# Spreading a top-2 expert choice over more steps of an attention pipeline, and moving three other pieces by a step

## The chip, the cores and the metric

The kernel runs on one core of a Trainium2 chip. The metric is the device time of one execution in microseconds, the median of several.

## The reference

One transformer layer on x of shape 32 x 256 x 128: attention with 16 heads and a causal mask, a residual and a layer norm, then a mixture of 8 experts of which each token uses 2, a residual and a layer norm.

```python
x = L0_attn_x
x = _layernorm(x + _L0_attn_ref(x, Q, K, V, W), axis=-1)
x = _layernorm(x + _L0_ffn_ref(x, Wg, W1, W3, W2), axis=-1)
...
logits = x_flat @ Wg
probs = jax.nn.softmax(logits, axis=-1)
top_w, top_idx = jax.lax.top_k(probs, K)
top_w = top_w / jnp.sum(top_w, axis=-1, keepdims=True)
```

## The kernel before, in words

The attention phase, the expert phase and the final phase run one after the other. The change lies in the attention phase only.

That phase works in **steps**. One step treats one pair of heads of one batch, so a batch of 256 tokens takes NP = 8 steps and a trip takes 16 steps (two batches). There are 16 trips. Trip 0 is written out, trips 1 to 14 are a hardware loop whose body is 16 steps, and trip 15 with a drain of 16 more steps is written out again. The step's number within the trip is k, from 0 to 15; its number within the batch is hp, from 0 to 7.

Each engine has its own instruction stream, written in one fixed order, and the engines meet through semaphores. Nothing reorders it. In a step k the engines do, for pair n:

- TensorE (`step` under `block.tensor`): it waits for `qk_ready`, then `aux`, which is whatever small matrix work the step has (logits, a value chunk, the prefix matmuls or a transposition of x1), then scores(n) into psS, the transpositions of the scaled probabilities of pair n-2, the projection of queries and keys of pair n+1 into psT, and the values of pair n-3. In steps with hp = 3 it ends with `mix`, 16 matmuls with the output weights for the batch before (they stand as 32 in the trace).
- VectorE: the second reciprocal of pair n-1 (L546), with hp = 4 the `residual` (L563), the four masked maxima of scores(n) (L589), the copies of transposed probabilities (L553), with hp = 4 the `moments` of the layer norm (L569, L573), and last of all the routing work of the step.
- ScalarE: `y_copy` (L468), `aux_copy` (a value chunk, the logits or the prefix sums out of psT), half of the exponentials of pair n (L496), `qk_copy` of pair n+1 (L447), the other half of the exponentials, and in one step the exponential of the gate gap (`egap`, L513).
- GpSimd: the scaling of the probabilities (L386), parts of the layer norm (L424 to L428, L406), and the slot scatters (L375), indirect DMAs that it issues itself.

psT is one bank that four kinds of work share: whatever `aux` puts there must be copied out before the projection of the next pair may use it.

The **route** of a trip's tokens is done in steps 8 to 15 of the next trip (`has_route`): choose the first expert, choose the second, the gate weights (`gates`), prefix sums of the choices on TensorE, places (`assign`, which needs the prefix sums), and 8 slot scatters. The last route is in the drain. `linker` makes each VectorE instruction of the route wait for the one ahead of it.

The numbers that place all of this are in the head of the function:

```python
CHOOSE, GATES, ASSIGN, SCATTER = NP, NP + 2, NP + 3, NP + 4
V_AT = {1: 0, 2: 1, 4: 2, 5: 3}
```

`V_AT` says in which hp which of a batch's four value chunks (L783 to L785, three matmuls and a copy L460) is computed.

Of the kernel before, what the change touches and what calls it, by code (L numbers as in the profile page):

```python
# [30 lines left out]
def attention_phase(nc, ctx, keep, xT, x, wq, wk, wv, wz, wg, w1, w3, w2, x1_dram, slot_list):  # L31
# [14 lines left out]
    NP = H // 2  # L46
    CHOOSE, GATES, ASSIGN, SCATTER = NP, NP + 2, NP + 3, NP + 4
    VC = 4
    V_AT = {1: 0, 2: 1, 4: 2, 5: 3}
# [42 lines left out]
    lg = sb("lg", [P, GROUPS // 2, E])  # L92
# [3 lines left out]
    lg2 = sb("lg2", [P, GROUPS // 2, E])  # L96
# [230 lines left out]
    def _(pool):  # L327
# [69 lines left out]
        def step(at):  # L397
# [16 lines left out]
            if at.k % (2 * NP) >= SCATTER and at.has_route(at.k % (2 * NP)):  # L414
                for g in range(2):
                    scatter(at.trip(), (at.k % (2 * NP) - SCATTER) * 2 + g)
# [21 lines left out]
    def _(act):  # L438
# [61 lines left out]
        def step(at):  # L500
# [9 lines left out]
            if at.has_route(GATES):  # L510
                act.wait_ge(gap_ready, at.trip() + 1)
                wait(act, entry_ready, at.trip())
                nc.scalar.activation(egap[:], gap[:], ACT.Exp).then_inc(egap_ready, 1)  # L513
# [17 lines left out]
    def _(dve):  # L531
# [44 lines left out]
        def step(at):  # L576
# [22 lines left out]
            if at.has_route(CHOOSE):  # L599
                choose_first(at.trip())  # L600
            if at.has_route(CHOOSE + 1):
                choose_second(at.trip())
            if at.has_route(GATES):
                gates(at.trip())
            if at.has_route(ASSIGN):
                assign(at.trip())
# [13 lines left out]
        def first_of(link, values, c):  # L620
            link(nc.vector.tensor_reduce(top[:, c], values[:], AX.X, ALU.max))
            link(nc.vector.tensor_tensor(eq[:], values[:], top[:, c].unsqueeze(2).to_broadcast([P, T4, E]), ALU.is_equal))
            link(nc.vector.tensor_tensor(lg2[:] if c else eq[:], eq[:], desc[:], ALU.mult))
            link(nc.vector.tensor_reduce(rank[:], (lg2 if c else eq)[:], AX.X, ALU.max))
            link(nc.vector.tensor_tensor(onehot[:, :, c], (lg2 if c else eq)[:],
                                         rank[:].unsqueeze(2).to_broadcast([P, T4, E]), ALU.is_equal))

        def choose_first(t):
            link, n = linker(t, 0)
            dve.wait_ge(lg_ready, t * 2 + 2)  # L630
            wait(dve, place_ready, t)
            first_of(link, lg, 0)
# [3 lines left out]
        def choose_second(t):  # L636
            link, n = linker(t, 6)
            first_of(link, lg2, 1)
# [595 lines left out]
```

## Time and profile before

| | |
|---|---|
| median of 3 runs | 1685.1 us (1680.33 to 1691.27) |
| the profiled execution's own time | 1680.64 us |
| its span | 1678.9 us |
| TensorE busy | 1500.8 us, 89% |
| GpSimd busy | 1044.8 us, 62% |
| ScalarE busy | 1013.7 us, 60% |
| VectorE busy | 949.8 us, 57% |
| mean granted TensorE clock | 0.96 |

The busy share of TensorE is a sum over matmuls whose ends are modelled, so it does not say that TensorE is the bound. What sets a step's length is seen from the distance between two instructions that every step has once, such as L447, and from what each engine waits for in between.

### The profile page before, as it was taken

What the parts mean: (1) busy time and instruction counts of PE and PEld (TensorE: products, weight loads), DVE (VectorE), ACT (ScalarE), POOL (GpSimd) and SP (SyncE); (2) the same over time, 40 slices, a digit from 0 to 9 for tenths busy, and PEclk for the clock granted to TensorE, in tenths of its full rate; (3) what the DMA queues carried; (4) which work ended last, traced back from release to release, by engine and by line L of the source; (5) the groups of instructions that cost most, each with busy time, mean ns of one, the idle gap of its engine ahead of it and who ended that gap; (6) DMA issues with size and microseconds to landing.
All of it is one profiled execution on the core that took longest, in us unless ns stands there. A gap on an engine that the chain in (4) does not pass through costs nothing. (4 is left out here: it accounts for less than half of the span.)

```text
span 1678.9 us, 43450 instructions
## 1 busy us (share of the span) xinstructions
PE 1500.8 (89%) x11448; PEld 1218.8 (73%) x11448; DVE 949.8 (57%) x4025; ACT 1013.7 (60%) x3446; POOL 1044.8 (62%) x1672
## 2 busy tenths in 40 slices
PE   6999999999999999999999999999199999999930
PEld 4777777777777777777777777776188888888830
DVE  4666667667576766667566665756333333333327
ACT  5766666666566666666666665665056666666626
POOL 6856475665657666465665646566366666666637
PEclk9999999999999999999999999999689999999975
DMA  7100000000000000000000000000022241111134
GB/s 217 33 11 11 10 10 19 10 10 10 10 10 20 10 10 10 10 10 16 13 10 10 10 10 10 10 14 5 6 48 49 50 148 49 48 47 49 45 126 186
DMA packets 67620, 58.38 MB, mean 35 GB/s; under 512 B 30736, under 2 KB 56464, under 8 KB 67472
## 3 DMA queue, kind: packets, MB, share of 16 engines
q1 hardware_dynamic: 53136, 33.79, 7.1%
q0 software_dynamic: 13184, 18.85, 4.1%
q10 hardware_dynamic: 1152, 4.19, 0.6%
q14 instruction: 106, 0.87, 0.3%
q8 instruction: 42, 0.69, 0.2%
HBM read 38.49 MB, written 18.30 MB: 34 GB/s over the span
## 5 line engine op out<-in xcount | busy, mean ns | idle before, releaser
L386 POOL TENSOR_TENSOR p_sb<-p_sb,rinv 128x256 f32<-128x256 f32 (+1 forms) x1024 | 492.5, 506 | 402.2 <-DVE rinv L546 401.5
L496 ACT ACTIVATE p_sb<-psS,nmax 128x256 f32<-128x256 f32 (+1 forms) x1024 | 423.0, 424 | 306.1 <-DVE nmax L589 304.3
L589 DVE CUSTOM_DVE_ANT_0 psS<-psS,mask 128x256 f32<-128x256 f32 (+1 forms) x1024 | 336.1, 391 | 136.1 <-PE psS L734 130.9
L553 DVE COPY pT_sb<-psPT 128x384 f32<-128x384 f32 x512 | 283.9, 554 | 9.2 <-PE psPT L745 4.8
L734 PE MATMUL psS<-qk_sb 64*128 64x256 f32 (+1 forms) x2048 | 239.9, 353 | 13.5 <-ACT qk_sb L447 13.5
L734 PEld LDWEIGHTS psS<-qk_sb 64*128 64x128 f32 x2048 | 182.4, 188 | 87.7 <-issue 39.0
L745 PE MATMUL psPT<-ident,p_sb 128*128 128x128 f32 x1536 | 231.6, 286 | 6.3 <-POOL p_sb L386 6.0
L766 PE MATMUL psYZ<-pT_sb,v_sb 128*64 128x256 f32 (+1 forms) x2048 | 225.0, 341 | 0.5 <-ACT yT_sb L468 0.5
L496 ACT ACTIVATION_READ_ACCUMULATOR p_sb<-psS,nmax 128x1 f32 x1024 | 212.7, 208 | 0.0
L745 PEld LDWEIGHTS psPT<-ident,p_sb 128*128 128x128 f32 x1536 | 165.4, 142 | 42.4 <-issue 5.7
L946 POOL DMA_INDIRECT y<-y_sb,slots x136 | 133.5, 981 | 89.9 <-ACT y_sb L972 86.1
L766 PEld LDWEIGHTS psYZ<-pT_sb,v_sb 128*64 128x64 f32 x2048 | 125.1, 137 | 73.7 <-issue 2.8
L996 DVE TENSOR_TENSOR xg_lo<-psXT,xg_hi 128x128 fp32r<-128x128 f32 x136 | 39.7, 292 | 244.3 <-ACT xg_hi L962 244.3
L546 DVE RECIPROCAL rinv<-rsum 128x2 f32<-128x2 f32 x512 | 84.9, 166 | 143.4 <-ACT p_sb L496 85.5
L468 ACT ACTIVATE yT_sb<-psYZ 128x256 f32<-128x256 f32 x256 | 102.5, 401 | 95.8 <-PE psYZ L775 87.4
L940 POOL DMA_INDIRECT xg<-x,slots x136 | 130.7, 961 | 47.6 <-issue 42.7
L447 ACT ACTIVATE qk_sb<-psT 128x512 f32<-128x512 f32 x256 | 152.0, 594 | 9.1 <-PE psT L722 9.1
L375 POOL DMA_INDIRECT slot_list<-entry,slot_u x128 | 127.7, 997 | 39.4 <-issue 29.4
L589 DVE DVE_READ_ACCUMULATOR2_ANT nmax<- 128x1 f32 x1024 | 145.5, 142 | 0.0
L1040 PE MATMUL psYO<-f,hidT_sb 128*128 x1088 | 143.8, 275 | 1.5 <-ACT hidT_sb L977 1.5
L1040 PEld LDWEIGHTS psYO<-f,hidT_sb 128*128 128x128 f32 x1088 | 132.1, 192 | 14.5 <-issue 1.9
L775 PE MATMUL psYZ<-wz_sb,yT_sb 128*128 128x128 f32 x1024 | 122.8, 279 | 0.5 <-ACT yT_sb L468 0.5
(140 smaller groups left out, 2715.8 us busy)
## 6 DMA issues: line engine op xcount, KB each, us to landing
xT_raw<-in_xT SPq DMA_DIRECT2D x32, 128.0 KB, 2.2
x_res<-in_x SPq DMA_DIRECT2D x32, 128.0 KB, 2.3
w_raw<-in_w SPq DMA_DIRECT2D x16, 256.0 KB, 5.7
x<-x_cur SPq DMA_DIRECT2D x32, 128.0 KB, 1.9
x_all<-x SPq DMA_DIRECT2D x4, 1024.0 KB, 10.9
ya<-y SPq DMA_DIRECT2D x8, 512.0 KB, 5.0
yb<-y SPq DMA_DIRECT2D x8, 512.0 KB, 5.9
out<-o ACTq DMA_DIRECT2D x8, 512.0 KB, 2.7
```

The lines of the kernel that those rows point to most:

```text
L375: nc.gpsimd.indirect_dma_start(out=slot_list, out_offset=bass.IndirectOffsetOnAxis(ap=slot_u[:, g:g + 1], axis=0), in_=entry[:, g], in_off ...
L386: last = nc.gpsimd.tensor_tensor(p[:, h, o:o + w], p[:, h, o:o + w], rinv[j][:, h, c:c + 1].to_broadcast([P, w]), ALU.mult)
L447: nc.scalar.activation(qk_sb[at.par(off)][:], T[:], ACT.Copy).then_inc(qk_ready, 1)
L496: nc.scalar.activation(p_sb[at.par(0, PB)][:, h * PH + o:h * PH + o + w], S[j][:, h * BANK + o:h * BANK + o + w], ACT.Exp, bias=nmax[j][:, ...
L553: nc.vector.tensor_copy(pT_sb[at.par(off)][:, h * PH:h * PH + PH], PT[:, h * BANK:h * BANK + PH]).then_inc(pT_evac, 1)
L589: nc.vector.tensor_tensor_reduce(out=s_ap, in0=s_ap, in1=mask[:, 2 * P - w:], scale=1.0, scalar=3.0e38, op0=ALU.add, op1=ALU.min, accum_ou ...
L734: last = nc.tensor.matmul(S[j][:, h * BANK + o:h * BANK + o + w], qk_sb[j][rows, q0:q0 + P], qk_sb[j][rows, C:C + w], start=True, stop=True)
L745: last = nc.tensor.transpose(PT[:, h * BANK + oT:h * BANK + oT + P], p[:, h * PH + o:h * PH + o + P], ident[:])
L766: last = nc.tensor.matmul(Y[h * HD:h * HD + HD, t * P:C], v_sb[jb][:, t, cols], keys, start=(t == 0), stop=(t == TC - 1))
L940: nc.gpsimd.indirect_dma_start(out=xg[t % XR][:], out_offset=None, in_=x1.rearrange("b c d -> (b c) d"), in_offset=bass.IndirectOffsetOnAx ...
L946: nc.gpsimd.indirect_dma_start(out=y, out_offset=bass.IndirectOffsetOnAxis(ap=entry[:, t, 1:2], axis=0), in_=y_sb[t % YR][:], in_offset=No ...
L1040: last = nc.tensor.matmul(YO[:, 0:D], hidT_sb[t % 2][:, a * P:a * P + P], w[:, a * D:a * D + D], start=(a == 0), stop=(a == A - 1))
```

## The change

The choice is cut into four pieces, each in a step of its own (8, 9, 10, 11 of the trip): `rank_first` for the first expert (top, equal, times rank), `pick_first` (rank, one-hot, blanked logits), `rank_first` for the second, `pick_second` (rank, one-hot, the sums of both and the gap). The instructions are the same. The prefix matmuls with their copy move from step 11 to step 12. `gates`, which stood alone in step 10, and the exponential of the gap move to step 12, where `assign` now follows them. In both batches of a trip the value chunks 2 and 3 move from hp 4 and 5 to hp 5 and 6. The scatters, two in each of steps 12 to 15, become three, three and two in steps 13 to 15.

```diff
-    CHOOSE, GATES, ASSIGN, SCATTER = NP, NP + 2, NP + 3, NP + 4
+    CHOOSE, ASSIGN, SCATTER = NP, NP + 4, NP + 5
     VC = 4
-    V_AT = {1: 0, 2: 1, 4: 2, 5: 3}
+    V_AT = {1: 0, 2: 1, 5: 2, 6: 3}
+    SCATTERS = [(0, 3), (3, 6), (6, 8)]
...
-                for g in range(2):
-                    scatter(at.trip(), (at.k % (2 * NP) - SCATTER) * 2 + g)
+                for g in range(*SCATTERS[at.k % (2 * NP) - SCATTER]):
+                    scatter(at.trip(), g)
...
-            if at.has_route(GATES):
+            if at.has_route(ASSIGN):
                 act.wait_ge(gap_ready, at.trip() + 1)
...
             if at.has_route(CHOOSE):
-                choose_first(at.trip())
+                rank_first(at.trip(), lg, 0)
             if at.has_route(CHOOSE + 1):
-                choose_second(at.trip())
-            if at.has_route(GATES):
+                pick_first(at.trip())
+            if at.has_route(CHOOSE + 2):
+                rank_first(at.trip(), lg2, 1)
+            if at.has_route(CHOOSE + 3):
+                pick_second(at.trip())
+            if at.has_route(ASSIGN):
                 gates(at.trip())
-            if at.has_route(ASSIGN):
                 assign(at.trip())
```

VectorE at the end of the step in which `assign` stands, before (step 11, ahead of the second reciprocal L546 and the `residual` L563 of step 12). `place` are the places, `count` the running counts of the experts.

```order
L553 COPY pT_sb<-psPT 128x384
L659 TENSOR_TENSOR place<-counts_sb,count 128x64
L617 REGISTER_ALU
L660 TENSOR_TENSOR place<-place,onehot 128x64
L617 REGISTER_ALU
L661 TENSOR_TENSOR count<-count,counts_sb 128x8
L662 TENSOR_REDUCE slot_f<-place 128x8
L663 CAST slot_u<-slot_f 128x8
L544 REGISTER_ALU
L546 RECIPROCAL rinv<-rsum 128x2
```

The same engine at the end of step 12 in the changed kernel, whose line numbers are 1 to 9 higher. What follows there is the reciprocal L547 and the maxima L590 of step 13.

```order
L554 COPY pT_sb<-psPT 128x384
L570 BN_STATS stats<-r_sb 128x6 x2
L574 BN_AGGR mv<-stats 128x2 x2
L658 TENSOR_SCALAR egap<-egap 128x4
L621 REGISTER_ALU
L660 RECIPROCAL entry<-egap 128x4
L621 REGISTER_ALU
L661 TENSOR_TENSOR entry<-entry,egap 128x4
L668 TENSOR_TENSOR place<-counts_sb,count 128x64
L621 REGISTER_ALU
L669 TENSOR_TENSOR place<-place,onehot 128x64
L621 REGISTER_ALU
```

`gates` and `assign` have moved behind the moments of step 12, and stand ahead of the maxima of step 13; the mix of step 11 is no longer beside `assign`.

TensorE from the mix to the scores of the next step (steps 11 and 12, and the same in steps 3 and 4), before:

```order
L775 MATMUL psYZ<-wz_sb,yT_sb 128x128 x16
L783 MATMUL psT<-wv_hi,xT_hi 128x512
L784 MATMUL psT<-wv_hi,xT_lo 128x512
L785 MATMUL psT<-wv_lo,xT_hi 128x512
L734 MATMUL psS<-qk_sb 128x256 x2
```

The same place in the changed kernel, here of steps 3 and 4:

```order
L784 MATMUL psYZ<-wz_sb,yT_sb 128x128 x16
L743 MATMUL psS<-qk_sb 128x256 x2
L743 MATMUL psS<-qk_sb 128x128 x2
L754 MATMUL psPT<-ident,p_sb 128x128 x6
L729 MATMUL psT<-xT_hi,wq_hi 128x256
```

The value chunk behind the mix is gone; it now stands ahead of the scores two steps on. In steps 11 and 12 the six small prefix matmuls take its place.

## Rows read from the trace of the kernel before

**Rows 1.** The timeline of ScalarE, L447 only: start, duration, the instruction, idle before it

```profile
600.03 0.60 ACT L447 ACTIVATE qk_sb<-psT 128x512 f32<-128x512 f32 x1
607.68 0.59 ACT L447 ACTIVATE qk_sb<-psT 128x512 f32<-128x512 f32 x1
611.87 0.59 ACT L447 ACTIVATE qk_sb<-psT 128x512 f32<-128x512 f32 x1
615.33 0.59 ACT L447 ACTIVATE qk_sb<-psT 128x512 f32<-128x512 f32 x1
...
631.27 0.60 ACT L447 ACTIVATE qk_sb<-psT 128x512 f32<-128x512 f32 x1
635.28 0.59 ACT L447 ACTIVATE qk_sb<-psT 128x512 f32<-128x512 f32 x1
642.45 0.59 ACT L447 ACTIVATE qk_sb<-psT 128x512 f32<-128x512 f32 x1
...
653.78 0.59 ACT L447 ACTIVATE qk_sb<-psT 128x512 f32<-128x512 f32 x1
660.48 0.59 ACT L447 ACTIVATE qk_sb<-psT 128x512 f32<-128x512 f32 x1
```

**Rows 2.** The timeline of TensorE, from the mix to the next scores

```profile
600.57 3.84 PE L775 MATMUL psYZ<-wz_sb,yT_sb 128*128 128x128 f32 x32
604.16 0.48 PE L783 MATMUL psT<-wv_hi,xT_hi 128*128 128x512 f32 x1
...
605.03 0.92 PE L734 MATMUL psS<-qk_sb 64*128 64x256 f32 x8
```

**Rows 3.** The timeline of VectorE, the residual and the maxima behind it, steps 4 and 12

```profile
605.19 0.42 DVE L563 TENSOR_TENSOR r_sb<-psYZ,x_res 128x256 f32<-128x256 f32 x1 [3.56 <-ACT yT_sb L468]
606.10 0.43 DVE L589 CUSTOM_DVE_ANT_0 psS<-psS,mask 128x256 f32<-128x256 f32 x1 [0.48 <-PE psS L734]
...
639.93 0.42 DVE L563 TENSOR_TENSOR r_sb<-psYZ,x_res 128x256 f32<-128x256 f32 x1 [2.36 <-ACT yT_sb L468]
640.87 0.43 DVE L589 CUSTOM_DVE_ANT_0 psS<-psS,mask 128x256 f32<-128x256 f32 x1 [0.52 <-PE psS L734]
```

**Rows 4.** The timeline of TensorE, the prefix matmuls and the scores behind them

```profile
631.92 0.20 PE L799 MATMUL psT<-onehot_b,tri 128*128 128x64 bf16 x1
...
632.16 0.92 PE L734 MATMUL psS<-qk_sb 64*128 64x256 f32 x8
```

**Rows 5.** The timeline of VectorE around `gates` in interval 11

```profile
632.87 0.17 DVE L649 TENSOR_SCALAR egap<-egap 128x4 f32<-128x4 f32 x1 [0.70 <-ACT egap L513]
...
633.70 0.43 DVE L589 CUSTOM_DVE_ANT_0 psS<-psS,mask 128x256 f32<-128x256 f32 x1
```

**Rows 6.** The timeline of VectorE, from the moments to the maxima of step 13

```profile
643.85 0.25 DVE L573 BATCH_NORM_AGGREGATE mv<-stats 128x2 f32<-128x6 f32 x2
...
645.06 0.43 DVE L589 CUSTOM_DVE_ANT_0 psS<-psS,mask 128x256 f32<-128x256 f32 x1 [0.84 <-PE psS L734]
```

**Rows 7.** The timeline of VectorE in the drain, `gates` and `assign` in a row

```profile
1190.87 0.17 DVE L649 TENSOR_SCALAR egap<-egap 128x4 f32<-128x4 f32 x1 [0.34 <-ACT egap L513]
...
1192.21 0.17 DVE L663 CAST slot_u<-slot_f 128x8 uint32<-128x8 f32 x1
```

**Rows 8.** The instructions of L659: duration in ns, minimum/median/maximum

```profile
L659 DVE TENSOR_TENSOR place<-counts_sb,count x16: 220/422/465, 132.6 to 1191.4; 128x64 f32<-128x64 f32 x16
```

**Rows 9.** The timeline of GpSimd behind the mix of step 11

```profile
643.00 0.97 POOL L386 TENSOR_TENSOR p_sb<-p_sb,rinv 128x256 f32<-128x256 f32 x2 [4.31 <-DVE rinv L546]
```

**Rows 10.** The view of waits, 64 to 1160 us: total us, times, longest us

```profile
DVE rinv L546 <- issue: 44.1, 12, 4.2
...
PE psPT L745 <- POOL p_sb L386: 3.4, 16, 0.4
...
DVE rinv L546 <- DVE lg L633: 2.7, 14, 0.2
```

**Rows 11.** The view by windows, a stretch behind a loop edge: busy, then PEclk

```profile
1025.00:1032.50 7.50, 6.45 (x27) 4.90 (x29) 3.88 (x17) 4.02 (x16) 6.36 (x11) 0.54 0.01 0
```

More of the change, by code:

```diff
@@ L618, in linker, with rank_first @@
             return link, n
-        def first_of(link, values, c):
+        def rank_first(t, values, c):
+            link, n = linker(t, 6 * c)
+            if c == 0:
+                dve.wait_ge(lg_ready, t * 2 + 2)
+                wait(dve, place_ready, t)
             link(nc.vector.tensor_reduce(top[:, c], values[:], AX.X, ALU.max))
@@ L623, in first_of, with pick @@
             link(nc.vector.tensor_tensor(lg2[:] if c else eq[:], eq[:], desc[:], ALU.mult))
+        def pick(link, c):
             link(nc.vector.tensor_reduce(rank[:], (lg2 if c else eq)[:], AX.X, ALU.max))
@@ L626, in first_of, with pick_first, pick_second @@
                                          rank[:].unsqueeze(2).to_broadcast([P, T4, E]), ALU.is_equal))
[L628 to L632, printed above, removed]
+        def pick_first(t):
+            link, n = linker(t, 3)
+            pick(link, 0)
             link(nc.vector.scalar_tensor_tensor(out=lg2[:], in0=onehot[:, :, 0], scalar=-BIG, in1=lg[:], op0=ALU.mult, op1=ALU.add))
             assert n[0] == 6
-        def choose_second(t):
-            link, n = linker(t, 6)
-            first_of(link, lg2, 1)
+        def pick_second(t):
+            link, n = linker(t, 9)
+            pick(link, 1)
             nc.vector.tensor_tensor(either_b[:], onehot[:, :, 0], onehot[:, :, 1], ALU.add)
```

## The prediction

> **What bounds the kernel now.** I read the page first, then the timeline of one trip, then the waits. By busy time TensorE leads, and looks like the bound. The timeline says otherwise. Take the distance between two `qk_copy` (L447), and call the stretch from the copy of pair k to that of pair k+1 interval k. A plain interval (k = 6) is 615.33 - 611.87 = 3.46 us, one with a value chunk (k = 5) 611.87 - 607.68 = 4.19 us [rows 1]. What repeats there is a loop over three engines: copy, scores, masked maximum, exponential, next copy. TensorE fills its share of it and then waits a little. So a step costs what stands inside that loop, and anything that delays the first maximum (L589) delays the next copy by the same amount.
>
> There are two exceptions. In intervals 4 and 12 TensorE runs the mix, and the other engines wait for it: interval 4 is 607.68 - 600.03 = 7.65 us. And at the back edge of the hardware loop VectorE sits idle for nothing that the trace names: 44.1 us in 12 waits [rows 10], which makes interval 0 as long as 660.48 - 653.78 = 6.70 us [rows 1]. Everything else repeats within some hundredths from trip to trip, so I work out one trip and multiply.
>
> **Value chunks out of the mix's shadow.** The chunk of interval 4 stands behind the mix: its matmuls start at 604.16, the scores at 605.03, so it holds TensorE for 0.87 us [rows 2]. Taking it away moves the scores up by 0.87. But the maximum can't follow so far: VectorE does the residual first, from 605.19 to 605.61, and that one waits for ScalarE's `y_copy`, which waits for the mix, not for the chunk. The maximum stood at 606.10 [rows 3]; it can now start 0.08 behind the residual's end (the distance that L589 keeps from the instruction ahead of it where it is not waiting, as behind the reciprocal ahead of 633.70 [rows 5]), at 605.69. Gain: 0.41 us. In interval 12 the same rows give 640.87 - (639.93 + 0.42 + 0.08) = 0.44 us [rows 3].
>
> The chunk goes to hp 6, a plain interval, and makes it one with a chunk: + (4.19 - 3.46) = 0.73 us [rows 1]. hp 5 had a chunk and keeps one. So the first batch of a trip loses 0.73 - 0.41 = 0.32 us. In the half of the chunk that was hidden behind the residual lies the whole loss.
>
> **Prefix matmuls.** They hold TensorE for 632.16 - 631.92 = 0.24 us [rows 4]. Behind the mix of step 11 they take the place of a chunk of 0.87 us. The scores then start 0.63 us earlier, not 0.87, which is still more than the 0.44 that the residual lets through, so nothing of the 0.44 is lost. Their input, the one-hot sums of `pick_second`, is made by VectorE while TensorE is in the mix. In interval 11, where they leave, nothing is gained (0.05 us at the most), though it is 635.28 - 631.27 = 4.01 us long where a plain one has 3.46 [rows 1]: what TensorE does in step 11 up to the mix needs nothing of the maximum of pair 11. The late maximum (633.70, held up by `gates`, which waited for `egap` [rows 5]) only eats into the time in which everyone waits for the mix.
>
> **The choice in four pieces.** For the same reason there is little to win. The waits of a reciprocal for the last instruction of the first choice are 2.7 us in 14 times [rows 10], 0.19 each. Between nothing and that the shorter piece can return; I take 0.07 us a trip, nearer to nothing, because interval 9 has a value chunk, whose scores come late anyway. The third piece falls in interval 11, where a late maximum costs nothing, the fourth in the mix.
>
> **Gates and assign behind step 12.** This is the dear part. `assign` stood at the end of step 11, where VectorE idles for 2.36 us beside the mix [rows 3]. Now `gates` and `assign` follow the moments of step 12, with the maxima of step 13 right behind them. The moments end at 643.85 + 0.25 = 644.10 [rows 6]. `egap` frees `gates` 632.87 - 631.27 = 1.60 us after the copy [rows 1, 5], here at 644.05, so the moments decide. How long both take in a row is seen in the drain: 1190.87 to 1192.38, that is 1.51 us [rows 7], which brings us to 645.61. The reciprocal of pair 12 (0.17 us, overlapping the last one a little) and 0.08 us put the maximum at 645.83, where it was 645.06 [rows 6], with 0.84 us of idle time ahead of it that is used up. Cost: 0.77 us, inside the loop, with nothing to cover it. The value chunk of interval 13 is why it isn't 1.5.
>
> A choice lies in that 1.51. L659 took 422 ns in the usual case and 220 ns in the drain [rows 8]. In the usual case GpSimd is scaling beside it; in the drain it is idle. In the new place it has scaled the first half of pair 12 by 643.97 [rows 9] and can't scale the second, whose reciprocal is behind `assign`. So I take the drain's durations. By the usual one the term would be 0.97 us, and at most 1.17 if L660 behind it, of the same size, lost as much.
>
> The Trainium skill (SBUF — State Buffer, "Who interferes with whom") has it that a VectorE instruction with two inputs in SBUF contends with a GpSimd instruction that reads SBUF, and that the one that comes later is blocked for the other's whole length. L659 lost 0.20 us beside a scaling that takes 0.97 in its two pieces [rows 9], less than a whole piece. By that rule one piece of half the 0.97 in this place would cost 0.5 us a trip, 7 us in all.
>
> **Scatters.** GpSimd is free until 643.00 [rows 9] and then works without a pause into the next trip, over the loop edge. It issues the same 8 scatters. Without the two of step 12, the layer norm pieces and the scaling of pair 13 come earlier; the third scatters of steps 13 and 14 put about the same work back. TensorE waited for a scaled pair 3.4 us in 16 times, 0.4 at the longest [rows 10]. If these waits go, it is worth 3.4 us; if each of 16 becomes as long as the longest, it costs 16 x 0.4 - 3.4 = 3.0. They lie where VectorE is idle at the loop edge, so I take nothing.
>
> **The sum.** Second batch of trips 1 to 15: -0.44 + 0.73 + 0.77 - 0.07 = +0.99, times 15 = 14.9 us. First batch of trips 1 to 15: 0.32 x 15 = 4.8. Trip 0 has a mix in its second batch alone: 0.3. In the drain `egap` now stands behind the copy of the prefix sums instead of beside them, and `gates` ahead of `assign` by its whole length: 0.6. Together +20.6 us. Against the profiled execution's own 1680.6 that is 1701.2. That execution lies 4.5 us under the median, so for the median I say 1685.1 + 20.6 = **1705.7 us**, 1.2% slower. About 1% is what a measurement of this kernel can tell from no change.
>
> **Rivals.**
>
> *Contention behind step 12.* GpSimd is not idle there, or `gates` starts later than the moments' end: the term is 0.97 to 1.28 instead of 0.77. For it: the 422 ns in the usual trip. Against: its scaling waits for a reciprocal that stands behind. +3 to +8 us, 1709 to 1714. Chance 0.12.
>
> *The clock.* TensorE will wait 0.8 us longer in interval 13 than now. Behind one loop edge, where the loop of the engines stands still for 3.7 us on average [rows 10], the granted clock was 0.54 of full speed over 7.5 us [rows 11], mostly the lower level of 1.2 GHz. TensorE was busy 6.45 us there; at 2.4 GHz the work would have taken half of that, 3.2 us less, of which I take 1.5 as lying on the path. If a third of the 15 new waits do it, 5 x 1.5 = +7.5 us: 1713. Against: the new wait is much shorter than the one at the edge. Chance 0.10.
>
> *The chunk is worth its full time.* The residual isn't in the way, since `y_copy` comes earlier when ScalarE has no chunk to copy. Then intervals 4 and 12 gain 0.87 and 0.63: 16 x 0.46 + 15 x 0.19 = -10 us, 1695. Against: `y_copy` stands ahead of the chunk's copy in its queue already. Chance 0.10.
>
> *Gates and assign are hidden.* Some of it starts before the moments or inside the chunk's cover: -11.6 us, 1694. Against: one queue, in order, 0.84 us of idle time. Chance 0.10.
>
> *Not slower: the loop edge gets shorter.* The 12 waits of 44.1 us are 3.7 us each [rows 10], and VectorE does nothing in them. If it waits there for its instructions and their load is slowed by the scatters around it, then a load that meets fewer of them is shorter. The edge comes 13 times, so 1.6 us off each would pay for the 20.6 us: 1685. It decides from waits of 2.1 us down. For it: the waits vary from trip to trip, and nothing named explains them. Against: as many scatters stand around the edge as before, GpSimd being busy right through it. Chance 0.08.
>
> The Trainium skill (Runtime: NRT & Kernel Launch, "Instruction fetch mechanics") says that a taken branch whose target is not on hand forces a load before the engine can go on. By that the wait is a load, which the change neither removes nor makes larger; only what runs beside it moves.
>
> **How the numbers follow.** The forecast has 0.50, with a range of its own of 1702 to 1709. Slower by over 1% (from 1702 up): 0.45 of the forecast's own and the two upper rivals, 0.67. Within 1%: the rest of the forecast, the two middle rivals and most of the last, 0.30. Faster by over 1%: 0.03. The range of 1691 to 1714 takes in both upper rivals and the two that lie at 1694 and 1695, and leaves out the loop edge's far end.
>
> **What the profile after would show.** Interval 4 at 7.24 us and interval 6 at 4.19. Intervals 11 and 12 together at 10.7, interval 13 near 4.96, interval 14 at 4.19. A maximum of pair 13 that starts right behind a reciprocal, with no idle time before it. L659's successor near 220 ns. The forecast is wrong if interval 13 stays at 4.19, if interval 4 falls below 7, or if interval 0 moves by over half a microsecond.

## The result and the profile after

The change makes the kernel slower. Its median is 1720.95 us (1720.36 to 1722.38, 4 runs) against 1682.71 us for the kernel before on the same chip; the ratio is 1.0219, with a 95% interval of 1.018 to 1.0259. The forecast was 1705.7 us and its range ended at 1714, so it missed by some 15 us. The profiled execution spans 1720.6 us against 1678.9, a difference of 41.7. The kernel before varies much more from execution to execution: 25 of them on another chip lie between 1677.3 and 1698.0 us, at mean granted clocks of 0.964 to 0.950. Its trace is of one of the shorter executions, so distances taken from traces come out some us larger than those of the medians.

The copies that start each interval tell where it went. ScalarE, L448 (L447 of before, [rows 1]): start, duration, instruction. The first two bound interval 4 of trip 8, the next two interval 6; then come pairs 11 to 15 of that trip and pairs 0 to 2 of the next, behind the loop edge.

```profile
625.36 0.59 ACT L448 ACTIVATE qk_sb<-psT 128x512 f32<-128x512 f32 x1
632.43 0.59 ACT L448 ACTIVATE qk_sb<-psT 128x512 f32<-128x512 f32 x1
636.63 0.59 ACT L448 ACTIVATE qk_sb<-psT 128x512 f32<-128x512 f32 x1
640.82 0.59 ACT L448 ACTIVATE qk_sb<-psT 128x512 f32<-128x512 f32 x1
...
656.71 0.59 ACT L448 ACTIVATE qk_sb<-psT 128x512 f32<-128x512 f32 x1
660.28 0.59 ACT L448 ACTIVATE qk_sb<-psT 128x512 f32<-128x512 f32 x1
667.27 0.60 ACT L448 ACTIVATE qk_sb<-psT 128x512 f32<-128x512 f32 x1
672.49 0.59 ACT L448 ACTIVATE qk_sb<-psT 128x512 f32<-128x512 f32 x1
676.69 0.59 ACT L448 ACTIVATE qk_sb<-psT 128x512 f32<-128x512 f32 x1
680.35 0.59 ACT L448 ACTIVATE qk_sb<-psT 128x512 f32<-128x512 f32 x1
686.88 0.60 ACT L448 ACTIVATE qk_sb<-psT 128x512 f32<-128x512 f32 x1
692.45 0.60 ACT L448 ACTIVATE qk_sb<-psT 128x512 f32<-128x512 f32 x1 [0.40 <-PE psT L731]
```

Worked out over trips 1 to 14 (medians, us; the edge lines are means over the 13 trips that begin at a back edge):

| interval | before | after | forecast |
|---|---|---|---|
| 4 | 7.65 | 7.08 | 7.24 |
| 6 | 3.47 | 4.19 | 4.19 |
| 11 and 12 | 11.18 | 10.57 | 10.7 |
| 13 | 4.19 | 5.22 | 4.96 |
| 14 | 3.47 | 4.19 | 4.19 |
| 0, behind the edge | 6.33 | 7.01 | as before |
| 1, behind the edge | 4.77 | 5.75 | as before |

The last two lines are 1.66 us in each of 13 trips, **21.6 us**: half the loss, and the prediction had put nothing there. The rest of the attention phase costs 17.4 us and what follows it 2.7; together 20.1, where the forecast had 20.6. That these two are so close is luck, as is told below.

The new place of `gates` and `assign`, VectorE in step 12, and then the same engine at the edge ([rows 3, 6] of before):

```profile
665.31 0.42 DVE L564 TENSOR_TENSOR r_sb<-psYZ,x_res 128x256 f32<-128x256 f32 x1 [3.22 <-ACT yT_sb L469]
665.69 0.43 DVE L590 CUSTOM_DVE_ANT_0 psS<-psS,mask 128x256 f32<-128x256 f32 x1
...
669.02 0.25 DVE L574 BATCH_NORM_AGGREGATE mv<-stats 128x2 f32<-128x6 f32 x2 [0.46 <-DVE stats L570]
669.19 0.14 DVE L658 TENSOR_SCALAR egap<-egap 128x4 f32<-128x4 f32 x1
...
669.66 0.22 DVE L668 TENSOR_TENSOR place<-counts_sb,count 128x64 f32<-128x64 f32 x1
...
670.66 0.17 DVE L547 RECIPROCAL rinv<-rsum 128x2 f32<-128x2 f32 x1
670.91 0.43 DVE L590 CUSTOM_DVE_ANT_0 psS<-psS,mask 128x256 f32<-128x256 f32 x1
...
680.69 0.56 DVE L554 COPY pT_sb<-psPT 128x384 f32<-128x384 f32 x1
685.05 0.17 DVE L547 RECIPROCAL rinv<-rsum 128x2 f32<-128x2 f32 x1 [3.80 <-issue]
```

The maxima of step 13 stand right behind the reciprocal, with no idle time ahead of them, as forecast. They start 3.64 us behind the copy of pair 13 where the forecast has 645.83 - 642.45 = 3.38. The 0.26 between them lies ahead of the moments' second instruction, L574, in a wait of 0.46 us.

TensorE: its new wait for the copy that ends interval 13, then its last work of trip 8 and the first value chunk and scores of the next:

```profile
673.14 0.50 PE L792 MATMUL psT<-wv_hi,xT_hi 128*128 128x512 f32 x1 [1.08 <-ACT qk_sb L448]
...
683.99 0.87 PE L775 MATMUL psYZ<-pT_sb,v_sb 128*64 128x256 f32 x8
687.53 0.50 PE L792 MATMUL psT<-wv_hi,xT_hi 128*128 128x512 f32 x1 [2.67 <-ACT qk_sb L448]
...
688.56 1.65 PE L743 MATMUL psS<-qk_sb 64*128 64x256 f32 x8
```

The same eight score matmuls took 0.92 us at the full clock [rows 2]; here 1.65. The view by windows, from 687.60 on (busy time of each engine, then PEclk, DMA share, GB/s), says why:

```profile
687.60:691.00 3.40, 3.40 (x15) 2.45 (x16) 0.98 (x7) 1.55 (x6) 3.01 (x4) 0.58 0.02 1
```

The granted clock is 0.58, mostly the lower level, 1.2 GHz. The waits of the whole loop (total us, times, longest):

```profile
PE psT L792 <- ACT qk_sb L448: 58.8, 42, 4.1
DVE rinv L547 <- issue: 55.8, 13, 5.2
...
DVE mv L574 <- DVE stats L570: 6.4, 14, 0.5
```

VectorE's unnamed wait at the edge is 55.8 / 13 = 4.29 us. Measured in the same way at all 13 edges of before, one of whose waits stands in another row than that of [rows 10], it was 3.61. TensorE's wait behind it grew from 2.08 to 3.15. Summed over the attention phase, TensorE ran at half clock for 20.4 us before, behind 5 of the 13 edges, and for 51.0 us after, behind each of them.

### The profile page after: what moved, and what is told of

The parts are those of the page before. It is cut to its first block and busy times, and to the rows that moved or that the text cites. A ratio compares the mean times of both kernels' runs of the same rounds, so it can differ in the third digit from the quotient of the medians.

```text
span 1720.6 us, 43450 instructions
## 1 busy us (share of the span) xinstructions
PE 1516.7 (88%) x11448; PEld 1229.5 (71%) x11448; DVE 943.4 (55%) x4025; ACT 1013.1 (59%) x3446; POOL 1045.0 (61%) x1672
## 3 DMA queue, kind: packets, MB, share of 16 engines
q10 hardware_dynamic: 1152, 4.19, 0.6%
## 5 line engine op out<-in xcount | busy, mean ns | idle before, releaser
L590 DVE CUSTOM_DVE_ANT_0 psS<-psS,mask 128x256 f32<-128x256 f32 (+1 forms) x1024 | 336.0, 390 | 160.3 <-PE psS L743 156.8
L743 PE MATMUL psS<-qk_sb 64*128 64x256 f32 (+1 forms) x2048 | 247.4, 361 | 9.7 <-ACT qk_sb L448 9.7
L743 PEld LDWEIGHTS psS<-qk_sb 64*128 64x128 f32 x2048 | 186.4, 194 | 87.8 <-ACT p_sb L497 45.0
L547 DVE RECIPROCAL rinv<-rsum 128x2 f32<-128x2 f32 x512 | 84.8, 166 | 158.6 <-ACT p_sb L497 85.8
L448 ACT ACTIVATE qk_sb<-psT 128x512 f32<-128x512 f32 x256 | 152.1, 594 | 8.9 <-PE psT L731 8.7
L590 DVE DVE_READ_ACCUMULATOR2_ANT nmax<- 128x1 f32 x1024 | 145.4, 142 | 0.0
```

Source lines behind the costliest of these rows:

```text
L448: nc.scalar.activation(qk_sb[at.par(off)][:], T[:], ACT.Copy).then_inc(qk_ready, 1)
L590: nc.vector.tensor_tensor_reduce(out=s_ap, in0=s_ap, in1=mask[:, 2 * P - w:], scale=1.0, scalar=3.0e38, op0=ALU.add, op1=ALU.min, accum_ou ...
L743: last = nc.tensor.matmul(S[j][:, h * BANK + o:h * BANK + o + w], qk_sb[j][rows, q0:q0 + P], qk_sb[j][rows, C:C + w], start=True, stop=True)
```

## The experiments

All are timed against the kernel before on their own chip (medians 1686.2, 1681.8, 1685.4 and 1682.2 us in the four groups). "Wait" is VectorE's mean wait at the edge, "TensorE" that of TensorE behind it, "low" the time at half clock in the attention phase, "packets" when the last packet of the x loads lands, counted from the copy of pair 0 (median). In the kernels with "hint" in their name the unnamed wait is gone, and the two columns give the longest idle time of each engine in the same stretch, for which the trace names another engine.

| kernel | us | ratio, 95% | wait | TensorE | low | packets |
|---|---|---|---|---|---|---|
| before | | | 3.61 | 2.08 | 20.4 | 0.0 |
| after | 1720.95 | 1.018 to 1.0259 | 4.29 | 3.15 | 51.0 | -2.6 |
| b_scatter332 | 1707.4 | 1.0047 to 1.0181 | 4.23 | 3.09 | 68.0 | -2.6 |
| b_values56 | 1702.1 | 1.0056 to 1.0109 | 4.14 | 3.00 | 61.2 | -0.6 |
| b_scatter422 | 1676.7 | 0.9919 to 0.9974 | 3.75 | 2.01 | 17 | 0.4 |
| a_fill | 1701.6 | 1.0068 to 1.0116 | 4.20 | 0.52 | 0 | -2.6 |
| a_traffic | 1728.0 | 1.0215 to 1.0289 | 4.64 | 2.78 | 54.4 | -2.6 |
| a_xlate | 1722.9 | 1.0182 to 1.0256 | 4.29 | 3.16 | 51.0 | 5.8 |
| a_xlate1 | 1709.3 | 1.0126 to 1.0203 | 3.71 | 2.57 | 30.6 | 1.8 |
| a_440 | 1725.1 | 1.0211 to 1.0285 | 4.35 | 2.85 | 54.4 | -2.6 |
| a_loop2 | 1702.2 | 1.0058 to 1.0126 | | | 30.6 | |
| b_loop2 | 1677.4 | 0.9946 to 0.9987 | | | 23.8 | |
| a_hint | 1676.6 | 0.993 to 0.9968 | 1.01 | 0.32 | 3.4 | |
| b_hint | 1660.1 | 0.9821 to 0.989 | 1.05 | 0.17 | 3.4 | |
| a_behind_hint | 1675.5 | 0.9926 to 0.9961 | 1.01 | 0.43 | 3.4 | |
| a_440_hint | 1717.5 | 1.0167 to 1.0241 | 1.05 | 2.15 | 44.2 | |
| b_422_hint | 1654.9 | 0.9768 to 0.9844 | 1.14 | 0.46 | 6.8 | |

### One part alone: b_scatter332, b_values56, b_scatter422

The kernel before with the scatters of the change and nothing else:

```diff
+    SCATTERS = {13: (0, 3), 14: (3, 6), 15: (6, 8)}
...
-                for g in range(2):
-                    scatter(at.trip(), (at.k % (2 * NP) - SCATTER) * 2 + g)
+                for g in range(*SCATTERS[at.k % (2 * NP)]):
+                    scatter(at.trip(), g)
```

> The kernel before with one part of the change alone: the slot scatters three, three and two in steps 13 to 15, the rest as it was. Theory A (the loss that was not forecast lies at the loop edge, because one more scatter is issued by GpSimd while VectorE's instructions are loaded there): intervals 0 and 1 of trips 2 to 14 grow from 11.10 us together towards 12.76, up to +21 us in all, the other intervals stay: about 1700 us. Theory B (the edge got longer because of the steps that were lengthened ahead of it, gates, assign and the value chunk, and not because of the scatters): the edge stays at 11.1, the time within 3 us of the kernel before.

Intervals 3 to 15 take 57.21 us in all where before has 57.23: in the steps themselves the scatters do cost nothing. Intervals 0 to 2 of the 13 trips take 224.1 us against 199.6, and the span is 22.9 us longer: the whole loss is at the edge.

The kernel before with the value chunks of the change:

```diff
-    V_AT = {1: 0, 2: 1, 4: 2, 5: 3}
+    V_AT = {1: 0, 2: 1, 5: 2, 6: 3}
```

> The kernel before with the value chunks 2 and 3 in hp 5 and 6 in place of 4 and 5, nothing else. By the intervals of the changed kernel (4: 7.65 to 7.08, 6: 3.47 to 4.19) a batch should lose 0.15 us where it has a mix, so 31 x 0.15 = 5 us in all, about 1688; my forecast's term was 0.32 in the first batch and 0.29 in the second, 9 us. Theory A says that the edge stays near 11.1 us a trip. Theory B says that it grows by over 0.5 us a trip, since a chunk now stands in interval 14, shortly ahead of the edge: 1695 and more.

Intervals 3 to 15 grow by 0.22 us a trip (4: 7.07; 6: 4.19; 12: 6.56; 14: 4.19), 3 us in all. Intervals 0 to 2 take 22.3 us more, of a span that is 24.2 us longer. So in these two traces either part alone lengthens the edge by as much as both together do. By the medians on their chip the two parts cost 21.2 and 15.8 us, less than the traces say, since the trace of before is of one of its shorter executions; both are clear of no change.

The kernel before with the scatters a step earlier and uneven:

```diff
+    SCATTERS = {11: (0, 4), 12: (4, 6), 13: (6, 8)}
```

> The kernel before with the scatters in other steps: four in step 11, where GpSimd waits for the mix, two in step 12, two in step 13, none in 14 and 15. Theory A: no scatter is issued while VectorE loads its instructions at the loop edge, its wait there falls from 3.7 us to under 3, TensorE's from 2.1 to 1.3 or less, the clock does not fall: 13 x (0.8 + 0.5) = -17 us, about 1665. Theory B: the scatters have no part in it, the edge stays at 11.1 us, the time at 1683 or up to 5 us over, as the layer norm of step 12 comes later in GpSimd's queue.

VectorE's wait did not shorten (3.75 against 3.61) and a trip takes 72.74 us on the mean against 72.67. What its trace is faster by stands behind the attention phase, 510.9 us against 515.8, and was not looked into. Within this one trace the wait follows the x loads: at the five edges where their last packet lands 1.1 to 1.8 us behind the copy it is 3.17 us on the mean, at the eight where it lands within 0.5 us of the copy 4.11.

### The clock by itself: a_fill

Transpositions of the identity into a bank that is free then keep TensorE at work over the edge:

```diff
+            if not at.first and not at.last and at.k == 0:
+                pe.wait_ge(p_ready, at.pair(0) * 4)
+                for _ in range(22):
+                    nc.tensor.transpose(S[at.par(1)][:, 0:P], ident[:], ident[:])
```

> The changed kernel with 22 more transpositions of the identity into a free score bank at the end of TensorE's step 0 of trips 1 to 14, where it otherwise waits 2.7 to 4.1 us for the instructions of VectorE (work without use, outputs the same). If the clock falls because of that wait, interval 1 returns from 5.57 to 4.19 us and interval 2 by some hundredths: 13 x 1.4 = -18 us, about 1703. If interval 1 is long for another reason (GpSimd's scatters, a load of TensorE's own instructions), it stays, and the time is 1721 or a little over, by up to 2.4 us for trip 1, which has no such wait.

TensorE at the edge, the filling first, then, behind the chunk, the scores:

```profile
673.71 2.62 PE L853 MATMUL psS<-ident 128*128 128x128 f32 x22
...
677.34 0.92 PE L743 MATMUL psS<-qk_sb 64*128 64x256 f32 x8
```

VectorE's wait is what it was (4.20 us) and interval 0 too (6.93), but the clock never falls, interval 1 is 4.19 us in every trip, and the span is 1720.6 - 1698.6 = 22.0 us shorter. So that is what the low clock behind the edges costs the changed kernel; by the ratios to the kernel before on their own chips (1.0219 and 1.0092) it is 21 us.

### Without the edge: loop2 and hint

The loop body written out for two trips (7 passes, 6 back edges), of both kernels:

```diff
-        with eng.Fori(1, TRIPS - 1) as i:
-            for k in range(2 * NP):
+        with eng.Fori(1, TRIPS - 2, 2) as i:
+            for k in range(4 * NP):
```

> The changed kernel with the loop's body written out for two trips, so that it is passed over 7 times and has 6 back edges in place of 13; no other instruction differs. Theory of the edge (the missed part of the loss lies where the body starts anew): intervals 0 and 1 together take 12.74 us there on the mean against about 8.05 for their counterparts 8 and 9, so 4.7 us for each back edge, and 7 fewer of them bring 33 us: 1688 us. Trips without an edge show intervals 0 and 1 of 3.8 and 4.2 us, and TensorE's clock falls only behind the 6 edges that are left. Theory of the steps (the missed part lies in the moved steps themselves and is only seen at trip starts): intervals 0 and 1 stay as long in trips without an edge, 1715 to 1721 us.

> The kernel before with its body written out for two trips in the same way. Theory of the edge: its intervals 0 and 1 take 11.10 us on the mean against 8.05, so 3.05 us for each back edge, 7 fewer bring 21 us: about 1663 us. The two loop2 kernels then stand 17.5 + 2.7 us apart for the steps and the tail, and 6/13 of the 21.6 us of the edges, 10 us: 30 us in all, in place of about 38 to 41. Theory of the steps: the distance stays 38 to 41 us and neither kernel gets faster by more than 5 us.

In trips that begin without an edge intervals 0 and 1 are 3.84 and 4.6 us (4.11 and 4.35 in b_loop2). The gain is smaller than expected, 20 and 7 us by the spans (33 and 21 expected), since each edge that is left costs more: TensorE waits 3.3 to 4.1 us at those of a_loop2, and the body, twice as long, is loaded in more pieces (198 instruction packets from 128 to 1128 us, against 69 in after). The two stand 24.8 us apart by the medians, where 30 was expected.

The same loop with its back edge announced ahead of time, of both kernels:

```diff
-        with eng.Fori(1, TRIPS - 1) as i:
+        with nc.Fori(1, TRIPS - 1, engines=[eng.engine], hint_back_edge=True) as i:
```

> The changed kernel with the loop's back edge announced ahead of time on every engine (a prefetch hint), nothing else. If VectorE's and TensorE's waits at the edge are the load of the body's first instructions after the jump, the hint takes up to 13 x 4.7 = 61 us away: about 1660 us, with no wait over 0.5 us at the edge and no low clock behind it. If the load cannot be moved ahead, or the wait is something else, 1716 to 1726 us and VectorE's waits at the edge stay at 4.3 us.

> The kernel before with the loop's back edge announced ahead of time on every engine. With the edges gone intervals 0 to 2 should take about 13.1 to 13.5 us a trip, as in trips without an edge, against 15.3 with one: 13 x 1.8 to 2.2 = 23 to 28 us less, 1655 to 1660 us. The distance of a_hint (1676.6) from it is then the moved steps alone: the theory that the steps cost 17.5 us and the tail 2.7 and the edges the rest gives 17 to 21 us. If the distance stays at 30 us or more, the edges do not hold the missed part of the loss.

VectorE at the edge of a_hint, where after had 3.80 us of idle time:

```profile
653.25 0.56 DVE L554 COPY pT_sb<-psPT 128x384 f32<-128x384 f32 x1
654.45 0.17 DVE L547 RECIPROCAL rinv<-rsum 128x2 f32<-128x2 f32 x1 [0.64 <-POOL p_sb L387]
```

And the DMA packets of the kind "instruction" on queue q14 from 128 to 1128 us (packets, MB, share), of before, of after and of a_hint:

```profile
q14 instruction: 70, 0.57, 0.4%
```

```profile
q14 instruction: 68, 0.56, 0.5%
```

```profile
q14 instruction: 4, 0.03, 0.0%
```

About five packets a trip are gone, and the wait with them. The unnamed wait was the load of the loop's instructions behind the jump; interval 0 is 3.91 us in every trip now. The changed kernel gains 44 us, the kernel before 25. Their distance falls from 38 us to **16.5** (18.2 by the spans). That is what the moved steps cost by themselves.

The Trainium skill (Runtime: NRT & Kernel Launch, "Instruction fetch mechanics") says that a taken branch whose target is not on hand forces a load before the engine can go on, an instruction fetch stall. The trace agrees: 3.6 to 4.3 us of VectorE's time at each edge, and none of it once the edge is announced.

### What lengthened the load: a_traffic, a_xlate, a_xlate1, a_440

Four small extra loads from ScalarE's queue, behind the copy that starts interval 0:

```diff
+            if at.k == 2 * NP - 1 and not at.last:
+                if not at.first:
+                    act.wait_ge(extra_landed, at.i * 64)
+                for n in range(4):
+                    act.dma_start(extra[:, n * 64:n * 64 + 64], xT[0][:, n * 64:n * 64 + 64]).then_inc(extra_landed, 16)
```

> The changed kernel with four extra small loads (128 x 64 each, into a buffer that nobody reads) issued from ScalarE's queue just behind the copy that starts interval 0, so that data moves over the DMA engines while the body's first instructions are loaded. Theory of the quiet queues (VectorE's wait at the edge is short, 2.7 to 3.0 us, in the few trips in which other packets lie 1 to 2.5 us behind the copy, and 4.0 to 4.5 where the queues are silent): the wait falls from 4.29 to about 2.9 us, TensorE's clock no longer falls behind the edge, 13 x 1.4 + 20 = 38 us less, 1683 us. Rival, contention: packets that share the queues with the load make it longer, 4.3 to 5 us, 1721 to 1731 us. No effect: 1719 to 1725 us, with some 0.3 us in interval 0 for ScalarE's issuing.

The wait became longer, 4.64 us, as contention would have it. Data in motion isn't enough to shorten the load.

The x loads themselves put off on SyncE's queue, behind two small loads (a_xlate, shown) or one (a_xlate1, with range(1)):

```diff
                 wait(sp, xt_split, at.batch(1))
+                if at.k == 0 and not at.first:
+                    for n in range(2):
+                        sp.dma_start(extra[:, 0:64], xT[0][:, 0:64]).then_inc(extra_landed[n], 16)
+                        sp.wait_ge(extra_landed[n], at.i * 16)
```

> The changed kernel (with its plain edge), with the load of the xT after next put off on SyncE's queue by a chain of two small loads, each waited for, some 3.5 us. In the kernel before the last packet of that load lands within 0.2 us of the copy that starts interval 0, in the changed one 2.6 us ahead of it. Theory of the quiet queues: VectorE's wait at the edge is shorter the nearer those packets lie to the load of instructions, so it falls from 4.29 to 2.9 to 3.6 us and TensorE's clock falls less often: 1695 to 1708 us. Rival, the packets are in the way or do not matter: 4.2 to 5 us and 1719 to 1730 us.

> As a_xlate, with one small load ahead of the xT load in place of two. Two moved the packets of the x loads by 7.5 us, to 2.5 to 4.9 us behind the copy that starts interval 0, past the load of instructions at 1.46 us; one should put their end at about 1.2 us, where it lay in the trips with the shortest waits (2.7 to 3.3 us). Theory of the quiet queues: VectorE's wait falls from 4.29 to 2.8 to 3.3 us, TensorE's clock falls behind few of the edges, 1690 to 1702 us. If the wait stays over 4 us the packets of those trips came with the short wait and did not cause it: 1719 to 1725 us.

Two overshot: the packets of the load that was put off run from 2.3 to 5.8 us behind the copy (medians), where the packet of instructions starts 1.43 us behind it, and the wait stayed at 4.29. One small load put them from 1.5 us ahead of the copy to 1.8 behind it. SyncE's issues in a_xlate1, whose copy of pair 0 is at 672.04, and its wait row:

```profile
667.48 0.35 SPq L307 DMA_DIRECT2D extra<-in_xT  x1
669.60 0.35 SPq L283 DMA_DIRECT2D xT_raw<-in_xT  x1
```

```profile
DVE rinv L553 <- issue: 48.2, 13, 4.5
```

48.2 / 13 = 3.71 us, 0.58 less than in after; the low clock falls from 51.0 to 30.6 us, and the time by 12 us. The edit puts one x load later and adds a small one ahead of it. The small one by itself doesn't do it, since a_xlate has it too, in the same place, and keeps the long wait. So the place of that x load bears on the wait, by 0.58 of the 0.68 us that the change had added. The expected 2.8 to 3.3 was too much to ask.

The changed kernel with its scatters 4, 4, 0, so that none stands in GpSimd's stream of step 15:

```diff
-    SCATTERS = [(0, 3), (3, 6), (6, 8)]
+    SCATTERS = [(0, 4), (4, 8), (8, 8)]
```

> The changed kernel (plain edge) with its scatters divided 4, 4, 0 over the same steps in place of 3, 3, 2, so that GpSimd issues none in the step ahead of the edge. If the scatters' issues or their packets lengthen the load of instructions, VectorE's wait falls from 4.29 to 3.6 us or less and the kernel is 15 us or more faster, 1690 to 1705 us. If they don't, the wait stays at 4.2 to 4.4 us, and only GpSimd's later work in intervals 1 and 2 can give something: 1705 to 1721 us.

The wait is 4.35 us. This is no edge without scatters. GpSimd runs late, so that those nearest to the copy of pair 0 start 1.4 and 0.1 us ahead of it and 3.0 and 4.2 us behind it. Those are the places they have in the kernel before, and the wait is still as long as in the changed one. So where the scatters lie around the load is not what set the two kernels apart.

That scatters beside a load make it slow is seen elsewhere. Away from the edge a trip loads instructions in three more places, and there such a packet takes 0.3 to 0.6 us both before and after. One of these places lies 11.6 us ahead of the copy of pair 0 in before; b_scatter422 has four scatters around it, the other kernels with a plain edge none. The packet there, in 3 us of before (642.22 is its start) and in 3 us of b_scatter422 (644.09):

```profile
q14 instruction: 1, 0.01, 0.9%
```

```profile
q14 instruction: 1, 0.01, 5.1%
```

That is 0.9% and 5.1% of 16 x 3 us, 0.4 and 2.5 us; over all such packets the medians are 0.43 and 2.18. At the edge, where every plain kernel has scatters, the packets take 1.64 us in before and 2.26 in after (medians of 27). A plain edge without scatters was not run; it is the obvious thing to try next.

### Where scatters do cost: a_440_hint, b_422_hint

> The same with the announced back edge. a_hint's intervals 0 to 2 take 13.5 us a trip, b_422_hint's, with no scatter in step 15, 12.83. If two scatters in step 15 hold the scaling of the next steps up on GpSimd, their leaving gives 0.7 to 1.1 us a trip, 10 to 15 us: 1661 to 1667 us. If they cost nothing there, as the prediction had it: 1674 to 1678 us.

It was to be faster than a_hint or the same; it is 41 us slower. GpSimd's four scatters of step 14 and the scaling behind them, all of it behind the copy of pair 0 at 674.36, and TensorE's wait for that scaling:

```profile
677.27 1.00 POOL L376 DMA_INDIRECT slot_list<-entry,slot_u  x1 [0.17 <-issue]
...
681.11 0.95 POOL L376 DMA_INDIRECT slot_list<-entry,slot_u  x1 [0.30 <-issue]
682.09 1.89 POOL L387 TENSOR_TENSOR p_sb<-p_sb,rinv 128x256 f32<-128x256 f32 x4
```

```profile
683.11 0.55 PE L754 MATMUL psPT<-ident,p_sb 128*128 128x128 f32 x3 [2.15 <-POOL p_sb L387]
```

A scatter holds GpSimd for 1.28 us ((681.11 - 677.27) / 3). Eight of them in two steps of 4.2 us push the scaling back until TensorE waits 2.15 us for it, in every trip, and the clock falls behind that wait as it did behind the edge: 44.2 us low. The idle time at the edge had hidden this debt.

The kernel before with 4, 2, 2 in steps 11 to 13 and the announced edge, where the four stand beside the mix:

> The kernel before with the announced back edge and the scatters one step earlier and 4, 2, 2 (the two edits that each made it faster). If what the earlier scatters gave (5 to 9 us) was only a shorter edge, nothing of it is left and the kernel stands within 3 us of b_hint, about 1657 us. If they also took waits out of the plain steps it is 5 us or more faster than b_hint.

Interval 2 falls from 5.05 us (b_hint) to 4.19, and a trip from 70.86 to 70.27. At 1654.9 us it is the fastest of all, 1.6 to 2.3% faster than the kernel before; its distance from b_hint, 5.2 us, is just over the 5 that the second theory asked for, and it is interval 2 that shortens.

### The term of gates and assign: a_behind_hint

a_hint with these two behind the maxima of step 13:

```diff
-            if at.has_route(ASSIGN):
-                gates(at.trip())
-                assign(at.trip())
...
+            if at.has_route(ASSIGN + 1):
+                gates(at.trip())
+                assign(at.trip())
             if at.has(-2):
                 copy_pT(at, -2, 0)
```

> a_hint with the gates and the assignment one place later on VectorE: behind step 13's maxima in place of ahead of them, everything else as in a_hint. The prediction's term of 0.77 us says that these instructions cost their whole length because they stand ahead of the maxima. If so interval 13 falls from 4.93 to about 4.2 us and 15 x 0.73 = 11 us come back: 1665 us. Rival: behind the maxima they stand ahead of the copies of the transposed weights and of the inversion, which TensorE waits for next, and the time comes back there: 1674 to 1680 us.

Interval 13 falls from 4.93 to 4.19 us: the place ahead of the maxima cost 0.74. But interval 14 grows by 0.11 and interval 1 by 0.55. TensorE's waits for GpSimd's scaling, in a_hint and then here:

```profile
PE psPT L754 <- POOL p_sb L387: 13.7, 41, 0.4
```

```profile
PE psPT L754 <- POOL p_sb L387: 20.5, 54, 0.8
```

In a trip that is 0.66 us of the 0.74 given back, and the time, 1675.5 us, is the rival's. Its place is another one, though. The rival had TensorE wait for the copies of the transposed weights; it waits for GpSimd, whose scatters now start some 0.5 us later against the copy of pair 0 and whose debt is paid in interval 1.

## Why the prediction was wrong, step by step

**Value chunks.** Right in kind, a little too dear. Intervals 6 and 14 are 4.19 as forecast. Intervals 4 and 12 gained more than the residual was said to let through: in interval 12 the maximum starts 0.38 us behind the residual's start, over its last hundredths, where I had put its length and 0.08 more. Interval 4 is 7.08, not 7.24. Alone they cost 0.22 us a trip, a third of the 0.61 in the sum, which is some 6 us too much over 15 trips.

**Prefix matmuls and the choice.** Right: intervals 11 and 12 took 10.57 us (forecast 10.7), interval 9 0.06 less (0.07).

**Gates and assign.** The term was 0.77, and with the instruction loads gone it is 4.93 - 4.19 = 0.74. GpSimd is idle beside L668, which took 0.22 us in all its 15 executions as the drain had it, so the rival of contention is out. In the changed kernel the term is 1.03, 0.26 too little in the sum. The rest comes with the wait of 0.46 us ahead of L574, which stands in 14 trips, is missing in a_hint and in the kernel before, and in trip 15, which is written out, where the interval takes 4.85. So it seems to go with the loop's instruction loads too; which engine's load holds it was not settled. What follows the last copy cost 2.7 us where the sum has 0.6 for the drain, and was not looked into. So the steps and the tail came to the forecast's 20 us by luck: the chunks were put some 6 us too high, gates and assign 4 too low and what follows the last copy 2.

**The step that failed is the loop edge, put at nothing under the scatters**: "Without the two of step 12, the layer norm pieces and the scaling of pair 13 come earlier", and "They lie where VectorE is idle at the loop edge, so I take nothing". The wait at the edge was taken as fixed. It grew by 0.68 us, and TensorE's clock fell behind all 13 edges in place of 5: 21.6 us. The first sentence named one cause, and stopped there. GpSimd and SyncE of before in that place:

```profile
645.50 1.04 POOL L375 DMA_INDIRECT slot_list<-entry,slot_u  x1 [0.17 <-issue]
646.84 0.97 POOL L375 DMA_INDIRECT slot_list<-entry,slot_u  x1 [0.30 <-issue]
647.83 0.21 POOL L424 TENSOR_TENSOR veps<-mv,eps 128x2 f32<-128x2 f32 x1
...
649.67 0.61 POOL L406 TENSOR_TENSOR x_cur<-x_cen,rstd 128x256 f32<-128x256 f32 x1
```

```profile
650.45 0.40 SPq L305 DMA_DIRECT2D x<-x_cur  x1
...
651.90 0.34 SPq L280 DMA_DIRECT2D xT_raw<-in_xT  x1
```

And of the changed kernel:

```profile
671.90 0.20 POOL L425 TENSOR_TENSOR veps<-mv,eps 128x2 f32<-128x2 f32 x1
...
673.71 0.61 POOL L407 TENSOR_TENSOR x_cur<-x_cen,rstd 128x256 f32<-128x256 f32 x1
```

```profile
674.49 0.40 SPq L306 DMA_DIRECT2D x<-x_cur  x1
...
675.94 0.34 SPq L281 DMA_DIRECT2D xT_raw<-in_xT  x1
```

Before, two scatters stood ahead of the layer norm, whose x_cur frees the store and with it the loads queued behind it; the last issue is 653.78 - 651.90 = 1.88 us ahead of the copy of pair 0. After, it is 680.35 - 675.94 = 4.41 us ahead. The last of their packets landed with that copy, 1.4 us ahead of the packet of instructions; now it lands 2.6 us ahead of the copy. In the 2.5 us from half a microsecond ahead of that copy, before has

```profile
q1 hardware_dynamic: 98, 0.08, 9.8%
q14 instruction: 1, 0.01, 5.2%
```

and after has no packet of queue q1:

```profile
q14 instruction: 1, 0.01, 4.9%
```

The instruction packets shown take about the same (5.2% and 4.9% of 16 x 2.5 us, 2.1 and 2.0 us); it is over all 13 edges that the load takes longer, 1.64 us before and 2.26 after (medians). VectorE waits 0.68 us more and TensorE 1.07, and its clock now falls behind all 13 edges. The intervals divide the new loss. Interval 0 is VectorE's wait and 2.72 us more in both kernels (6.33 - 3.61 and 7.01 - 4.29), so its 0.68 x 13 = 8.8 us are the wait. Interval 1 is 4.19 us at each of the 8 edges of before where the clock stayed up, and 5.3 to 6.7 where it fell in either kernel, so its 0.98 x 13 = 12.7 us are the clock. By a_fill the clock is 22 us of the changed kernel's time in all; before pays for 5 edges already.

What made the wait longer is shown in part. b_scatter332 moves the scatters alone, its x loads end 2.6 us early too, and it has the long wait; a_xlate1 puts the last of these loads back and is 12 us faster than the changed kernel, each against before on its own chip, with intervals of the two ratios that still overlap a little. This does not explain b_values56, which moves no scatter: its x loads end 0.6 us early and the wait is 4.14, and at the three edges where they end 0.1 to 0.5 us behind the copy, as late as in before, it is 4.2 to 4.4. Why a load of instructions is faster beside these packets and not beside those of a_traffic is open, and so is what b_values56 adds.

**The rivals.** The clock rival had the right mechanism in the wrong place. It set it on the new wait behind interval 13, which is 1.08 us long and behind which the clock stays up (intervals 14 and 15 are 4.19 and 3.66 us), and priced it at 7.5 us. The edge, where the clock was known to fall [rows 11], was the place where a little more wait would count 13 times. The rival of the loop edge had the right object and the wrong sign: it asked whether a load that meets fewer scatters is shorter. It is, where b_scatter422 lets one see it, but the change took no scatter away from the edge. The prediction said that it would be wrong if interval 0 moved by over half a microsecond; it moved by 0.68.

## What to carry to other kernels

A wait that nothing names at a loop's back edge is worth an experiment before anything else is tuned: here announcing the edge was worth 25 to 44 us, more than any placing of the steps gained. When a piece is moved ahead of or behind a queue of transfers, follow the transfers until they land and ask what they now lie beside, even if every engine has slack. A wait that sits next to the point where TensorE's clock falls has to be priced with the clock, not by its own length.

## What the runs showed of the hardware

The clock: in the changed kernel TensorE waits 2.66 to 4.09 us at the edges and runs at half clock behind each; a wait of 1.08 us behind interval 13 leaves the clock up in every trip. With 2.15 us in a_440_hint it fell behind 11 of 13 edges. The length of the wait alone doesn't decide: in b_values56 the clock stayed up behind waits of 2.8 and 3.2 us, and in before it fell behind one of 2.1.

Loads of instructions: a packet of 8 KB took 0.3 to 0.6 us with no scatter near it, and with four scatters around it, in b_scatter422, 1.8 to 2.7 us. With the back edge announced, queue q14 carried 4 such packets in 1000 us in place of 68 to 70.

An idle time hides debts of other engines. With the edge's idle time gone, interval 2 grew from 4.2 to 5.05 us in both hint kernels, because GpSimd's eight scatters (1.28 us each) had been using it to catch up.
